# Two-layer graph network: list scatters with a bound on the index, and metadata pieces at other tiles

## The edit

The list scatters get a bound on the index (`CAP - 1`): an element with a larger index is left out of the scatter. On VectorE the pieces of metadata work stand about three tiles earlier. The round trip of the totals and of the lists through DRAM goes from GpSimd's queue to the sync queue, at tiles 22, 23, 27 and 28; the stores and loads of the window metadata stand at tiles 3 and 5 instead of 7 and 9, the weights' loads at tile 7 instead of 3. The record load for stage d goes from before barrier 1 to before barrier 2. The unrolled first rounds are longer on the sync queue (29 for 11) and shorter on VectorE (35 for 37).

```diff
@@ move_a, sync queue
                 if isinstance(n, int) and n == 3:
+                    store_meta()
+                if isinstance(n, int) and n == 5:
+                    load_meta()
+                if isinstance(n, int) and n == 7:
                     load_weights()
-                if isinstance(n, int) and n == 7:
-                    store_meta()
-                if isinstance(n, int) and n == 9:
-                    load_meta()
+                if isinstance(n, int) and n == 22:
+                    sp.wait_ge(s_totals, 1)
+                    sp.dma_start(totals, rank_last[:, :]).then_inc(s_totals_out, 16)
+                if isinstance(n, int) and n == 23:
+                    sp.wait_ge(s_totals_out, 16)
+                    sp.dma_start(tot_c, totals.rearrange("p c -> (p c)").partition_broadcast(P)).then_inc(s_totals_in, 16)
+                if isinstance(n, int) and n == 27:
+                    sp.wait_ge(s_need, 1)
+                    for at, width in ((0, 1), (1, 2), (3, 2)):
+                        sp.dma_start(lists[0, at * P:(at + width) * P].rearrange("(p c) -> p c", c=width),
+                                     need_i[:, at:at + width]).then_inc(s_lists_out, 16)
+                if isinstance(n, int) and n == 28:
+                    sp.wait_ge(s_lists_out, 3 * 16)
+                    sp.dma_start(meta_row[0:1, NEED:NEED + 5 * P], lists).then_inc(s_lists_in, 16)
...
-            rounds(sp, move_a, NT + 4, peel=11)
+            rounds(sp, move_a, NT + 4, peel=29)
@@ GpSimd: the same totals and lists round trips are taken out
...
                             nc.gpsimd.indirect_dma_start(
-                                left[j], bass.IndirectOffsetOnAxis(ap=pos_4[:, j:j + 1], axis=0), id_4[:, j:j + 1], None
-                            ).then_inc(filled, 16)
+                                left[j], bass.IndirectOffsetOnAxis(ap=pos_4[:, j:j + 1], axis=0), id_4[:, j:j + 1], None,
+                                bounds_check=CAP - 1, oob_is_err=False).then_inc(filled, 16)
...
             load_records(bx, left_b, 0, rec_b, 1, 0)
-            load_records(dx, left_d, 0, rec_d, 1, 1)
             pool.sem_inc(bl_turn, 1)
             pool.sem_inc(dl_turn, 1)
             pool.wait_ge(bx.rec_in, 16)
-            pool.wait_ge(dx.rec_in, 16)
             barrier(pool, 1)
...
                 add_sums(2 * w, w % 2, w)
+            load_records(dx, left_d, 0, rec_d, 1, 1)
             pool.wait_ge(bm.added, NW * 16)
+            pool.wait_ge(dx.rec_in, 16)
             barrier(pool, 2)
@@ chores(n), VectorE: pieces 1 and 2 become 0; 3 becomes 1; 4 and 5 become 2; 10 to 36 become 7 to 33
...
-                if n == 22:
+                if n == 19:
                     setup.link(nc.vector.tensor_copy(rank_last[:, 1:2], rank_e[:, NG * TJ - 1:NG * TJ]))
                     dve.sem_inc(s_totals, 1)
...
-                if n == 28:
+                if n == 25:
                     dve.wait_ge(s_totals_in, 16)
                     leftover_count(0)
...
-                if n == 31:
+                if n == 28:
                     leftover_places(1, pos_d)
                     dve.sem_inc(s_pos, 1)
...
-            rounds(dve, a_step, NT + 1, peel=37)
+            rounds(dve, a_step, NT + 1, peel=35)
```

More of the change, by code:

```diff
@@ L510, in _ @@
                 pool.dma_start(whole[:, AW:], zero[:, 0:LIST_ROWS // P - AW].bitcast(I32)).then_inc(s_list_zero, 16)
[L512 to L522, removed]
             pool.wait_ge(s_lists_in, 16)
@@ L982, in chores @@
             def chores(n):
-                if n == 1:
+                if n == 0:
                     dve.wait_ge(s_dst, 16)
@@ L988, in chores @@
                                                        AX.X, ALU.min))
-                if n == 2:
                     setup.link(nc.vector.tensor_reduce(high[:, :].rearrange("p (u a) -> p a u", u=2),
@@ L992, in chores @@
                                                        AX.X, ALU.max))
-                if n == 3:
+                if n == 1:
                     setup.link(nc.vector.tensor_tensor(low[:, :], low_tile[:, 0:SIDES], low_tile[:, SIDES:], ALU.min))
@@ L1000, in chores @@
                                                        ALU.arith_shift_right))
-                if n == 4:
+                if n == 2:
                     flags(1, low_tile[:, :].rearrange(by_tile, u=2))
-                if n == 5:
                     flags(2, low[:, :].unsqueeze(1).to_broadcast([GP, 2, SIDES]))
                     dve.sem_inc(s_meta_made, 1)
-                if n == 10:
+                if n == 7:
                     dve.wait_ge(s_dst_cols, 16)
@@ L1011, in chores @@
                         start_bc[:, :].unsqueeze(2).to_broadcast([P, NG, TJ]), ALU.subtract))
-                if n == 11:
+                if n == 8:
                     setup.link(nc.vector.tensor_tensor(away_t[:, :], tile_bc[:, :], dst_c_i[:, :], ALU.subtract))
-                if n == 12:
+                if n == 9:
                     kill_pads(rel)
                     kill_pads(away_t)
-                if n == 13:
+                if n == 10:
                     setup.link(nc.vector.tensor_scalar(far, away_t[:, :], -float(SIDE), None, ALU.is_le))
                     setup.link(nc.vector.scalar_tensor_tensor(far, rel[:, :], float(P), far, ALU.is_ge, ALU.max))
-                if n == 14:
+                if n == 11:
                     setup.link(nc.vector.scalar_tensor_tensor(far, rel[:, :], 0.0, far, ALU.is_ge, ALU.mult))
-                if n == 15:
+                if n == 12:
                     setup.link(nc.vector.tensor_tensor_scan(rank_e, far, far, 0.0, ALU.add, ALU.max))
-                if n == 16:
+                if n == 13:
                     setup.link(nc.vector.tensor_copy(rank_last[:, 0:1], rank_e[:, NG * TJ - 1:NG * TJ]))
                     setup.link(nc.vector.tensor_tensor(pos_b, far, rank_e, ALU.mult))
-                if n == 17:
+                if n == 14:
                     setup.link(nc.vector.tensor_scalar(far, rel[:, :], float(P), None, ALU.is_ge))
@@ L1032, in chores @@
                         side_bc.rearrange("p (w a) -> p w a", a=SIDES), ALU.subtract))
-                if n == 18:
+                if n == 15:
                     setup.link(nc.vector.tensor_tensor(
@@ L1036, in chores @@
                         side_c.rearrange("p (w a) -> p w a", a=SIDES).unsqueeze(2).to_broadcast(per_pair), ALU.add))
-                if n == 19:
[L1038 to L1042, removed]
-                if n == 22:
+                if n == 16:
+                    setup.link(nc.vector.scalar_tensor_tensor(far, rel[:, :], float(SIDE), far, ALU.is_ge, ALU.max))
+                if n == 17:
+                    setup.link(nc.vector.scalar_tensor_tensor(far, rel[:, :], 0.0, far, ALU.is_ge, ALU.mult))
+                if n == 18:
+                    setup.link(nc.vector.tensor_tensor_scan(rank_e, far, far, 0.0, ALU.add, ALU.max))
+                if n == 19:
                     setup.link(nc.vector.tensor_copy(rank_last[:, 1:2], rank_e[:, NG * TJ - 1:NG * TJ]))
@@ L1046, in chores @@
                     setup.link(nc.vector.tensor_tensor(pos_d, far, rank_e, ALU.mult))
-                if n == 23:
[L1048 to L1053, removed]
+                if n == 20:
+                    flagged_units(0, 0)
+                if n == 21:
+                    flagged_units(0, 1)
+                if n == 22:
+                    flagged_units(1, 0)
+                if n == 23:
                     flagged_units(1, 1)
                     setup.link(nc.vector.tensor_scalar(lane_cap[:, :], lane[:, :], float(CAP), None, ALU.add))
-                if n == 27:
+                if n == 24:
                     setup.link(nc.vector.tensor_scalar(need_t[:, 0:1], lane[:, :], float(P), float(P), ALU.mult, ALU.add))
@@ L1063, in chores @@
                     dve.sem_inc(s_need, 1)
-                if n == 28:
+                if n == 25:
                     dve.wait_ge(s_totals_in, 16)
                     leftover_count(0)
-                if n == 29:
+                if n == 26:
                     leftover_count(1)
-                if n == 30:
+                if n == 27:
                     leftover_places(0, pos_b)
-                if n == 31:
+                if n == 28:
                     leftover_places(1, pos_d)
                     dve.sem_inc(s_pos, 1)
-                if 32 <= n < 32 + SIDES:
-                    a = n - 32
+                if 29 <= n < 29 + SIDES:
+                    a = n - 29
                     on = slice(a * SIDE, (a + 1) * SIDE)
@@ L1081, in chores @@
                                                        -float(a * SIDE), ALU.subtract, ALU.subtract))
-                if n == 32 + SIDES:
+                if n == 29 + SIDES:
                     setup.link(nc.vector.tensor_scalar(at_w[:, :], at_w[:, :], -1.0, None, ALU.mult))
```

## The computation

```python
h = jnp.maximum(_layernorm(x), 0.0)
# layer 0
deg = segment_sum(ones, dst, N); agg = segment_sum(h[src], dst, N)
t = h @ W_self + b_self + (agg / max(deg, 1)) @ W_neigh
t = prelu(layernorm(t) * gamma + beta, alpha)
x = x + (t + h)
h = jnp.maximum(_layernorm(x), 0.0)
# layer 1 (MUL = 128): per-edge weights from a small net
x0, x1 = lin(h[:, :128], W_up0), lin(h[:, 128:], W_up1)
w1, w2, w3, w4 = split(mlp(edge_attr_8))
# per edge: products of w, x0[src] / x1[src] and edge_attr_4, summed at dst
msg0, msg1 = segment_sum(m0, dst), segment_sum(m1, dst)
x = x + concat(lin(msg0, W_out0), lin(msg1, W_out1)) / 10
```

## Where the time went without the edit

| | |
|---|---|
| time, median of 3 | 2895.81 us (2884.55 to 2903.88) |
| profiled execution | 2891.7 us, span 2890.2 us, mean granted clock 0.934 |
| PE busy | 2557.0 us (88%) |
| VectorE busy | 1826.9 us (63%) |
| GpSimd busy | 1821.9 us (63%) |
| ScalarE busy | 1212.7 us (42%) |
| chain that ended last | PE 61%, DMA 12%, issue 8%, DVE 6%, POOL 6%; DMA left_d<-id,pos 4% |

### Its profile

One profiled execution on the slowest core, in us unless ns is written; L12 is line 12 of the kernel. 1 busy time (PEld: TensorE's weight loads), 2 busy tenths in 40 slices (PEclk: granted clock), 3 DMA queues, 4 the chain that ended last, 5 costly groups with the idle time before them and its releaser, 6 DMA issues.

```text
span 2890.2 us, 63710 instructions
## 1 busy us (share of the span) xinstructions
PE 2557.0 (88%) x17687; PEld 1368.9 (47%) x17687; DVE 1826.9 (63%) x4147; ACT 1212.7 (42%) x3246; POOL 1821.9 (63%) x1878
## 2 busy tenths in 40 slices
PE   7965249999999888888887799999999999999998
PEld 3432024444444444444445655555555555555554
DVE  5742000012233446667787199999999999999996
ACT  3432036666666666666665422222222222222222
POOL 1011257777777777777771177777777777777773
PEclk9988669898899999899999899999999999999999
DMA  8788348898999999999996488787788777887785
GB/s 277 224 158 114 53 125 237 232 249 241 258 253 260 265 264 270 274 277 286 276 290 208 148 222 213 210 212 213 213 213 213 211 210 212 213 213 211 214 211 121
DMA packets 334183, 633.24 MB, mean 219 GB/s; under 512 B 100307, under 2 KB 155076, under 8 KB 334022
## 3 DMA queue, kind: packets, MB, share of 16 engines
q0 software_dynamic: 156944, 467.05, 59.7%
q1 hardware_dynamic: 110566, 123.63, 16.7%
q10 hardware_dynamic: 66640, 42.18, 4.7%
HBM read 486.98 MB, written 145.68 MB: 219 GB/s over the span
## 4 chain that ended last, share of the span: by engine, by line
PE 61%; DMA 12%; issue 8%; DVE 6%; POOL 6%; ACT 4%; ACTq 2%; POOLq 1%; DVEq 0%; SPq 0%
PE psum L1519 13%; PE psum L1540 9%; PE psum L1493 7%; PE psum L1552 7%; PE psum L1530 7%; PE psum L1390 5%; PE psum L1376 4%; DMA left_d<-id,pos 4%; PE psum L1347 4%; PE psum L1364 3%; DMA rows_alone<-table,src_idx 2%; POOL rows_alone L607 2%; POOL work L607 2%; PE psum L1438 1%; DMA work<-in_x 1%
## 5 line engine op out<-in xcount | busy, mean ns | idle before, releaser
L607 POOL DMA_INDIRECT work<-table,src_idx x784 | 782.0, 997 | 284.6 <-issue 226.7
L607 POOL DMA_INDIRECT rows_alone<-table,src_idx x784 | 772.9, 986 | 289.7 <-issue 224.1
L1519 PE MATMUL psum<-late,big 64*128 64x512 f32 x1568 | 392.3, 617 | 0.1
L1390 PE MATMUL psum<-net 128*128 128x256 f32 (+1 forms) x1176 | 372.9, 440 | 1.7 <-ACT net L778 1.0
L1234 DVE TENSOR_TENSOR big<-psum,rows_alone 128x768 f32<-128x768 f32 x392 | 370.7, 946 | 0.0
L1234 DVE TENSOR_TENSOR big<-psum,work 128x768 f32<-128x768 f32 x392 | 370.5, 945 | 0.0
L1168 DVE TENSOR_SCALAR deg<-late 128x1 f32<-128x1 f32 x49 | 7.4, 150 | 529.1 <-DMA late<-acc 529.1
L1540 PE MATMUL psum<-big 128*32 128x256 f32 x4704 | 289.7, 379 | 0.0
L1390 PEld LDWEIGHTS psum<-net 128*128 128x128 f32 (+1 forms) x1176 | 202.0, 198 | 124.0 <-issue 106.8
L742 ACT ACTIVATE apart<-iota_n,away_t 128x32 f32<-128x32 f32 x784 | 187.5, 310 | 138.1 <-POOLq L222 78.6
L1540 PEld LDWEIGHTS psum<-big 128*32 128x32 f32 x4704 | 152.9, 110 | 184.6 <-issue 117.3
(11 more groups left out here) (217 smaller groups left out, 3521.8 us busy)
## 6 DMA issues: line engine op xcount, KB each, us to landing
acc<-work POOLq DMA_DIRECT2D x98, 256.5 KB
hidden<-net ACTq DMA_DIRECT2D x98, 256.0 KB
big<-hidden SPq DMA_DIRECT2D x196, 128.0 KB, 3.2
out<-big POOLq DMA_DIRECT2D x98, 256.0 KB
acc<-late SPq DMA_DIRECT2D x50, 256.5 KB, 5.7
out<-late SPq DMA_DIRECT2D x50, 256.0 KB, 9.7
late<-acc SPq DMA_DIRECT2D x49, 256.5 KB
work<-in_x SPq DMA_DIRECT2D x49, 256.0 KB, 4.3
```

The costliest lines, as they stand in the source:

```text
L607: nc.gpsimd.indirect_dma_start(rows[s][:, j * D:(j + 1) * D], None, table, bass.IndirectOffsetOnAxis(ap=src_idx[s][:, j:j + 1], axis=0)).t ...
L1390: nc.tensor.matmul(psum[:, 5 + n, 0:HALF], w, h, start=True, stop=True).then_inc(net_layer[n], 1)
L1519: nc.tensor.matmul(psum[:, 2 * i2 + a, :], h3_in[part, s, i2 * P:(i2 + 1) * P], w4_sb[part, :], start=True, stop=True).then_inc(x_.weights, 1)
```

## Timing with the edit

New time over old: 0.9567, so faster.

The changed kernel takes 2770.46 us (median of 4, 2762.72 to 2777.96) beside 2899.85 us for the kernel before in the same comparison: a ratio of 0.9567, 95% interval 0.9532 to 0.9602. That is 129 us less.

A forecast was written before the change was run, and what follows sets the result against it. List scatters set the first stage's end; cheaper units, an earlier start and the moved record load bring its barrier from 385 to about 265 us. The 2500 us behind stay: 2896 - 120 = 2776 us, range 2748 to 2815.

The forecast's parts named there:

- the stage ends with the scatters, and a unit costs a landing plus about 6 us of issue: First stage, list scatters: landings of 3 to 6 us beside tiles, 9 to 12 us a unit, 90 to 120 us for ten instead of 204.
- the tiles lose their contention and end near 235 us: First stage, layer-norm tiles: without the scatters' contention they end near 235 us; before, none is left from 320 us.
- barrier 1 moves from about 385 to about 265 us: End of the first stage: the barrier near 385 us moves to about 265 us, taking 120 us off the kernel.
- the record load for stage d hides before barrier 2: The d record load, about 7 us, leaves barrier 1 and hides in the wait for window adds before the second.
- all behind barrier 1 stays: Everything behind the first barrier, 2500 us bound by gathers and by TensorE, should stay.
- 13 us for metadata pieces that stand earlier: First stage: metadata chain three tiles earlier, some 13 us, a few perhaps lost to sync-queue waits; scatters start near 155 us.
- scatters no cheaper, 2875 us: Rival for the list scatters: skipped elements cost as much as written ones; about 2875 us without sync-queue delays; within 1% given 0.06.
- The reason behind the right number: List scatters: almost every element is an unlisted edge written as 4 bytes to a spare row; the bound removes those writes.

## Looking back

### Why the prediction was right

- **The main cause.** The list scatters set the end of the first stage before: ten units (a unit is four scatters of 128 elements of 4 bytes), each waited for, 203.6 us. They were slow because the elements that aren't listed were all written to neighbouring spare rows, 4 bytes apart. The bound leaves these writes out, and the ten units take 102.3 us. Bounding the index alone, with nothing moved, took the kernel from 2891.79 to 2784.14 us (ratio 0.9638, 0.9589 to 0.9688). The whole change took it from 2899.85 to 2770.46 us (0.9567, 0.9532 to 0.9602). So the bound is worth about five sixths of the gain.
- **Forecast: the stage ends with the scatters, and a unit costs a landing plus about 6 us of issue.** Right. Landings fell from 15 to 20 us to 3.2 to 4.7 us beside the tiles and from 8 to 9 us to 2.1 us alone; 3 to 6 us was forecast. Ten units took 102.3 us; 90 to 120 us was forecast.
- **Forecast: the tiles lose their contention and end near 235 us.** Right: between 200 and 240 us 9 tiles pass, 4 in the kernel before, and none is left at 240 us. The granted clock goes the same way. From 170 to 310 us it was 0.82 before, with TensorE busy for 88 of 140 us; from 155 to 240 us it is 1.00 (2.4 GHz) after, with 84 of 85 us busy, and the stretch without tiles ahead of stage b, at 0.50 (1.2 GHz) from 320 to 360 us before, is shorter.
- **Forecast: barrier 1 moves from about 385 to about 265 us.** The first gather behind it moved from 392.6 to 269.9 us, by 122.7 us, where 120 was forecast. Each term came out near its size, so the sum didn't need errors to cancel: 101.3 us from the ten units (84 to 114 forecast), 14.6 us from the earlier start (13), 6.8 us from the record load (7).
- **Forecast: the record load for stage d hides before barrier 2.** Right. It runs at 1413 us, when GpSimd has nothing else to do: one wait of 107.8 us stood there before, and 95.8 us are left behind the load. From barrier 1 to barrier 2 nothing was added (1242.5 us with it, 1242.9 us with the bound alone, where the record is loaded before barrier 1).
- **Forecast: all behind barrier 1 stays.** Nearly: from barrier 1 to barrier 2 it took 1248.0 us before and 1242.5 us after. Kernels that don't differ there spread as much (1242.9 us with the bound alone, 1245.1 us with all but the bound, 1238.8 and 1244.6 us with the spare rows apart), so the difference isn't put down to the change. It is most of what the measured 129 us have beyond the 122.7 us.
- **The term that holds only with cheap scatters: 13 us for metadata pieces that stand earlier.** The prediction added it to the rest also in its rival case, "scatters no cheaper, 2875 us", which is 20 us under the 2896 us of the kernel before. With all of the change but the bound, the scatters began 13.9 us earlier and ended 0.5 us earlier, and the time was 2881.68 beside 2891.79 us (ratio 0.9982, 0.9953 to 1.0011): 10 us by the medians, not 20. There an earlier start put one more unit beside tiles, at 16 to 23 us a landing instead of 8. With the bound a smaller part is given back. Set beside the kernel with the bound alone, the rest of the change brought the first gather from 286.7 to 269.9 us: 14.2 us from the start and 6.9 us from the record load, less 4.3 us that the ten units took longer, nine of them beside tiles now instead of seven.
- **The reason behind the right number was only half right.** The prediction put the cost down to the spare elements being written at all, and said that the gain comes since with the bound those writes go away. The writes do go away, but their number isn't what cost. With every element written and only the spare rows put 512 bytes apart instead of 4, the kernel took 2764.62 us (ratio 0.9566, 0.9517 to 0.9615), as fast as with the bound; with 64 bytes between them, 2768.21 us in one run. What cost was that nearly all of a scatter's 128 writes of 4 bytes went to neighbouring words, within 512 bytes, in each of the four lists.
- **What the Trainium skill says of it.** The Trainium skill (DMA: Bandwidth & Descriptors, Specifications) has it that below 512 bytes the DMA engine does a read-modify-write. That is in keeping with 4-byte writes being dear, but size alone doesn't decide: writes of the same size land alone in 2.1 us with 64 bytes between them and in 8 to 9 us side by side. The same page of the Trainium skill (Anatomy of one DMA) puts most of a DMA's fixed time of about 2 us down to the target memory's receipt for the write. The 2.1 us landings agree with it. The 8 to 9 us ones, with the engines' queue at 0.6%, would fit a longer wait for such a receipt; the traces don't show where that time passes.
- **What stays open.** How neighbouring writes hold each other and the tiles up: the runs show that it hangs on the spacing, not whether the unit in which they wait for each other is a line, a bank or a channel of the memory, nor at which distance below 64 bytes the cost begins.

### What to carry to other kernels

Elements that are thrown away still have an address: don't send them to a compact block of spare words. Skip them by a bound on the index, or put the spare places apart (512 bytes cured it here, and 64 bytes did in one run); either took a landing alone from 8 to 2.1 us and, more important, gave the tile transfers beside it their bandwidth back. When two strands slow each other, time won by starting one of them earlier can be given back in the overlap (13.4 of 13.9 us here without the bound), so take away the contention first and price the earlier start after that.

### What the runs showed of the hardware

- Small writes to neighbouring words slow the traffic beside them: tile packets held their engines for 0.215 us, against 0.088 us with the bound and 0.091 us with the spare rows 512 bytes apart, while the scatters' own packets took 0.5% of the engines' time. In 200 to 240 us the DMA share was 0.91 and 0.95 at 115 and 137 GB/s in the two kernels with such writes, and 0.70 at 230 and 231 GB/s in the two just named; a high share with a low rate is the sign to look for.
- A scatter of 128 words of 4 bytes lands, alone, in 7.9 to 9.4 us with neighbours 4 bytes apart, in 2.12 us with 64 bytes, 2.13 us with 512 bytes, and in 2.1 us with the unlisted elements skipped.
- The bound costs GpSimd next to nothing: a scatter instruction on `left_d` has a median of 982 ns with it and 967 ns without. The packets recorded don't get fewer either: under 512 B it is 100307 both before and with the bound alone, and 100724 both with the whole change and with all of it but the bound. So their number doesn't show what was skipped.
